# Layer two's attention output: three groups to one output bank and one normalisation, moments of the first queries taken mid-way

**Profile.** One profiled execution on the slowest core, in us unless ns is written; L12 is line 12 of the kernel. 1 busy time (PEld: TensorE's weight loads), 2 busy tenths in 40 slices (PEclk: granted clock), 3 DMA queues, 4 the chain that ended last, 5 costly groups with the idle time before them and its releaser, 6 DMA issues.

```text
span 279.8 us, 9302 instructions; the slowest of 8 cores (270.2 to 279.8 us)
## 1 busy us (share of the span) xinstructions
PE 250.8 (90%) x3713; PEld 166.1 (59%) x3713; DVE 209.0 (75%) x449; ACT 183.9 (66%) x381; POOL 40.4 (14%) x113
## 2 busy tenths in 40 slices
PE   6797878979999998999999999989999899999950
PEld 2473645767998665655756765645665455666630
DVE  6469666665776899998899977986898898774040
ACT  2122046652992777798599388876987877999930
POOL 8710533000002030000000200000000000000000
PEclk9699799995999999999999999997999999999985
DMA  6999999999100002000000000000000000000001
GB/s 123 334 144 110 126 146 248 323 268 204 35 0 2 4 10 32 4 0 2 2 2 4 1 5 2 2 2 0 6 2 4 0 2 2 6 2 2 2 4 46
DMA packets 8896, 15.48 MB, mean 55 GB/s; under 512 B 1175, under 2 KB 7592, under 8 KB 8744
## 3 DMA queue, kind: packets, MB, share of 16 engines
q1 hardware_dynamic: 7120, 13.35, 22.1%
q10 hardware_dynamic: 1728, 1.48, 4.4%
HBM read 10.25 MB, written 1.49 MB: 42 GB/s over the span
## 4 chain that ended last, share of the span: by engine, by line
PE 67%; issue 10%; DMA 9%; DVE 6%; ACT 4%; ACTq 1%; SPq 0%; POOL 0%; DVEq 0%; POOLq 0%
PE s_psum L2078 19%; PE s_psum L2015 13%; PE s_psum L2053 9%; DMA s_keys<-s_pc_k 6%; PE s_psum L2045 4%; DVE s_m_parts L2326 4%; DMA s_hT<-in_ctxT 3%; PE s_psum L2095 3%; PE s_psum L2135 3%; PE s_psum L2145 3%; ACT s_probs L2229 2%; PE s_psum L2167 2%; PE s_psum L2116 2%; PE s_psum L2112 2%; PE s_psum L1961 2%
## 5 line engine op out<-in xcount | busy, mean ns | idle before, releaser
L2326 DVE TENSOR_REDUCE s_m_parts<-s_psum 128x1 f32<-128x512 f32 (+3 forms) x288 | 158.0, 602 | 24.9 <-PE s_psum L2015 22.8
L2229 ACT ACTIVATE s_probs<-s_psum 128x512 f32<-128x512 f32 (+2 forms) x272 | 136.6, 575 | 31.1 <-PE s_psum L2053 20.4
L2078 PE MATMUL s_psum<-s_probs,s_values 128*32 128x128 f32 (+1 forms) x2048 | 74.1, 278 | 0.5 <-issue 0.5
L2015 PE MATMUL s_psum<-s_keys,s_queries 50*128 50x512 bf16 (+2 forms) x320 | 59.1, 341 | 9.2 <-DMA s_keys<-s_pc_k 4.2
L2078 PEld LDWEIGHTS s_psum<-s_probs,s_values 128*32 128x32 f32 (+1 forms) x2048 | 52.4, 110 | 15.7 <-issue 11.2
L2053 PE MATMUL s_psum<-s_queries,s_keys 50*128 50x256 bf16 (+1 forms) x416 | 41.3, 276 | 2.0 <-DVE s_m_parts L2326 1.2
L2015 PEld LDWEIGHTS s_psum<-s_keys,s_queries 50*128 50x128 bf16 (+1 forms) x320 | 18.4, 97 | 28.5 <-issue 8.6
L2053 PEld LDWEIGHTS s_psum<-s_queries,s_keys 50*128 50x128 bf16 (+1 forms) x416 | 14.8, 95 | 19.3 <-issue 6.9
L1826 POOL COPY s_inverse_wide<-s_inverse 128x128 f32<-128x128 f32 x24 | 6.9, 289 | 106.7 <-DVE s_inverse L2341 106.7
L2045 PE MATMUL s_psum<-s_queries,s_keys 99*128 99x128 bf16 (+1 forms) x192 | 17.9, 225 | 1.5 <-issue 1.3
L1817 POOL CAST s_m_pieces<-s_m_all 128x4 bf16<-128x4 f32 x24 | 4.6, 193 | 95.8 <-DVE s_m_all L2335 95.8
(11 more groups left out here) (113 smaller groups left out, 239.3 us busy)
## 6 DMA issues: line engine op xcount, KB each, us to landing
s_keys<-s_kp SPq DMA_DIRECT2D x2, 802.0 KB
s_mask<-in_mask SPq DMA_DIRECT2D x2, 800.5 KB, 19.1
s_w_1q<-in_w_1q SPq DMA_DIRECT2D x2, 640.0 KB, 15.1
s_hT<-in_ctxT SPq DMA_DIRECT2D x1, 1152.0 KB, 11.5
s_keys<-s_pc_k ACTq DMA_DIRECT2D x6, 176.2 KB, 10.3
s_keys<-s_pc_k SPq DMA_DIRECT2D x6, 176.2 KB, 12.7
s_w<-in_w SPq DMA_DIRECT2D x2, 512.0 KB, 23.0
s_keys<-s_kp SPq DMA_DIRECT2D x2, 401.0 KB
```

Of the source, the lines that this page charges most:

```text
L2015: last = mm(ps[:, i * w:(i + 1) * w], q, k, start=True, stop=True)
L2078: last = mm(out_ps[32 * j:32 * j + 32, 0:job.NQ], v, probs[0:r, (FIRST_UNIT[n] + unit) % NPROB, c:c + job.NQ], start=start, stop=stop)
L2229: nc.scalar.activation(probs[0:r, unit % NPROB, 0:c], bank(step)[0:r, 0:c], ACT.Exp, scale=SCALE[job.layer]).then_inc(probs_ready, 1)
L2326: dve.tensor_reduce(largest, bank(step)[:, 0:len(heads) * w].rearrange("p (j k) -> p j k", k=w), AX.X, ALU.max)\
```

**Timings so far.**

| | value |
|---|---|
| time, median of 3 runs | 280.54 us (278.29 to 281.63) |
| the profiled execution's own time | 281.54 us |
| its span, slowest core | 279.8 us (the eight: 270.2 to 279.8) |
| granted TensorE clock, mean of a core | 0.948 to 0.970 |
| TensorE matmul (PE) busy | 250.8 us, 90%, 3713 instructions |
| VectorE (DVE) busy | 209.0 us, 75%, 449 instructions |
| ScalarE (ACT) busy | 183.9 us, 66%, 381 instructions |
| GpSimd (POOL) busy | 40.4 us, 14%, 113 instructions |
| chain that ended last, by engine | PE 67%, issue 10%, DMA 9%, DVE 6%, ACT 4% |

**Task.**

```python
# layer one: 16 heads of depth 16; keys and values from concat([context, x]), mask on the context
attn_out = softmax(where(full_mask, q @ k / DH, -inf)) @ v @ out_w + out_b + latents
x1 = gelu(rmsnorm(attn_out) @ mlp_w1 + mlp_b1) @ mlp_w2 + mlp_b2 + latents
# layer two: 32 heads of depth 8 in 8 groups of 4 (one key/value head per group), 1601 context keys
q, k, v = x1 @ Wq + bq, ctx @ Wk + bk, ctx @ Wv + bv
out = softmax(q @ k / sqrt(8) + mask) @ v @ Wo + bo + x1
y = (out - mean(out)) * rsqrt(var(out) + EPS) * gamma + beta
```

**Change tried.** Three groups of layer two now share one output bank. Group G keeps its 9 value columns at rows 9 * (G % 3) of each 32-row strip, with zeros elsewhere, and the products of groups 0 to 2, 3 to 5, and 6 to 7 add up in the bank; only the last job of such a batch is closed. So there are 6 closes in layer two, where there were 16 (layer one keeps its 8). One denominator matmul picks 12 columns instead of 4, the output weights are laid out for three groups per matmul (12 loads instead of 4), and the values are written by three VectorE instructions per step instead of one. The ring of exponentials has 16 places (12 before). Mean, variance and first multiplication of the first 128 queries are taken by a step of its own, inside the order of steps, and those of the second 128 after the last projection. The string MERGE is written anew throughout; its first line is shown.

```diff
+WIDE = L1.D + 1
+BATCH = 32 // WIDE
+OPENS = [job.layer is L0 or job.G % BATCH == 0 for job in JOBS]
+CLOSES = [job.layer is L0 or job.G % BATCH == BATCH - 1 or job.G == L1.NG - 1 for job in JOBS]
+CLOSE_NO = [sum(CLOSES[:n]) for n in range(NJOBS)]
+NCLOSES = sum(CLOSES)
...
-NPROB = 12
+NPROB = 16
...
-            [x for n in range(NJOBS) for x in PRODUCTS[FIRST_PRODUCT[n]:FIRST_PRODUCT[n + 1]] + [("read", n)]],
-            [(kind, n) for n in range(NJOBS) for kind in ("den", "spread", "proj")],
+            [x for n in range(NJOBS) for x in PRODUCTS[FIRST_PRODUCT[n]:FIRST_PRODUCT[n + 1]] + [("read", n)][0:CLOSES[n]]],
+            [(kind, n) for n in range(NJOBS) if CLOSES[n] for kind in ("den", "spread", "proj")],
...
+    return placed + [("moments", 1), ("stats",)] + [("norm", blk) for blk in range(QB)]
...
-    "AAAABBAABHBBHCCLCBCCCCCDCIDCCCECCECECDEEFCCEDCCCCFCLFECEGEEDEEGCFCDCGCCCECEEFFCDECECEFGCDFFCGECECCEGCECECEGDCFGFFCCGGDCG"
...
+    "AAAAAABBBBHHCCCBCCCLCCDICBCCDCCECECECEDEFCCCEDCCCFFCECECDEEGCEEFDGCCFCECFECGECEGDCECFELCGCCDFCCEGCFECDECEEEGFCCCGDFFCECG"
...
-        w_o1 = sb("w_o1", [P, L1.NG, H], F32)
+        w_o1 = sb("w_o1", [P, -(-L1.NG // BATCH), H], F32)
...
+                        for g in range(BATCH):
+                            pool.memset(values1[:, :, g::BATCH, WIDE * g + L1.D:WIDE * g + WIDE], 1.0).then_inc(cleared, 1)
...
+                        if JOBS[n].layer is L0:
+                            wide, narrow = inverse_wide[:, c % 2], inverse[:, c % 2, 0:4].unsqueeze(2).to_broadcast([P, 4, 32])
+                        else:
+                            held = JOBS[n].G % BATCH + 1
+                            wide = inverse_wide[:, c % 2, :, 0:WIDE * held].rearrange("p j (g r) -> p j g r", r=WIDE)
+                            narrow = inverse[:, c % 2].rearrange("p (j g) -> p j g", g=BATCH)[:, :, 0:held].unsqueeze(3).to_broadcast([P, 4, held, WIDE])
+                        pool.tensor_copy(wide, narrow).then_inc(widened, 1)
...
+                            for g in range(BATCH):
+                                n = len(range(g, L1.NG, BATCH))
+                                sp.dma_start(w_o1[32 * j + WIDE * g:32 * j + WIDE * g + L1.D, 0:n],
+                                             t["w_o1"].rearrange("(g j d) n -> j d g n", j=4, d=L1.D)[j][:, g::BATCH]).then_inc(in_last, 16)
...
-                                pe.wait_ge(v1_done, V1_STEPS)
-                            if n:
-                                pe.wait_ge(out_read, n)
+                                pe.wait_ge(v1_done, BATCH * V1_STEPS)
+                            if n and OPENS[n]:
+                                pe.wait_ge(out_read, CLOSE_NO[n])
...
-                        start, stop = kb == 0, kb == job.layer.NKB - 1
+                        start, stop = OPENS[n] and kb == 0, CLOSES[n] and kb == job.layer.NKB - 1
...
+                        pe.wait_ge(out_read, b + 1)
+                        tile = pick[JOBS[n].layer]
+                        mm(take(step)[:, 0:tile.shape[1]], out_T[:, b % 2, 0:P], tile[:], start=True, stop=True).then_inc(ring_full, 1)
...
+                        mm(take(step)[:, 0:P], inverse_wide[:, b % 2].rearrange("p j r -> p (j r)"), ident[:], start=True, stop=True).then_inc(ring_full, 1)
...
+                        if job.layer is L1 and job.qbs[0] == 1:
+                            pe.wait_ge(y_step[0], 1)
+                        pe.wait_ge(multiplied, b + 1)
...
+                            for G, qb in job.streams:
+                                last = mm(sum1_ps[:, qb * H:(qb + 1) * H], attended[:, b % 2, 0:P], w_o1[:, G // BATCH],
                                           start=False, stop=(G == L1.NG - 1), skip_group_check=True)
...
+                        nc.scalar.copy(out_T[:, b % 2, 0:JOBS[n].NQ], out_ps[:, 0:JOBS[n].NQ]).then_inc(out_read, 1)
...
+                            dve.tensor_tensor(values1[:, kb0:kb0 + kbs, g::BATCH, WIDE * g:WIDE * g + L1.D], new[:, :, g::BATCH],
+                                              bias[:, g::BATCH].unsqueeze(1).to_broadcast([P, kbs, n, L1.D]), ALU.add).then_inc(v1_done, 1)
...
+                            dve.reciprocal(grid(inverse[:, b % 2]), grid(bank(step)[:, 0:4 * BATCH])).then_inc(inverted, 1)
...
+                        dve.tensor_tensor(attended[:, b % 2, 0:P], bank(step)[:, 0:P], out_T[:, b % 2, 0:P], ALU.mult).then_inc(multiplied, 1)
...
+                    if kind == "moments":
+                        blk = a[0]
+                        dve.wait_ge(projected, NCLOSES if blk else CLOSE_NO[N0 + L1.NG])
+                        dve.bn_stats(stats[:, blk], sum1_ps[:, blk * H:(blk + 1) * H]).then_inc(stat_step, 1)
+                        dve.wait_ge(stat_step, 2 * blk + 1)
+                        dve.bn_aggr(mean_var[:, blk], stats[:, blk]).then_inc(stat_step, 1)
+                        dve.wait_ge(stat_step, 2 * blk + 2)
+                        if blk:
+                            dve.tensor_scalar(std[:].unsqueeze(2), mean_var[:, :, 1:2], EPS, None, ALU.add).then_inc(stat_step, 1)
+                        dve.scalar_tensor_tensor(out=y[:, blk], in0=sum1_ps[:, blk * H:(blk + 1) * H], scalar=mean_var[:, blk, 0:1], in1=gamma,
+                                                 op0=ALU.subtract, op1=ALU.mult).then_inc(y_step[blk], 1)
                     if kind == "stats":
-                        dve.wait_ge(projected, NJOBS)
-                        for blk in range(QB):
-                            dve.bn_stats(stats[:, blk], sum1_ps[:, blk * H:(blk + 1) * H]).then_inc(stat_step, 1)
-                        for blk in range(QB):
-                            dve.wait_ge(stat_step, QB)
-                            dve.bn_aggr(mean_var[:, blk], stats[:, blk]).then_inc(stat_step, 1)
-                        dve.wait_ge(stat_step, 2 * QB)
-                        dve.tensor_scalar(std[:].unsqueeze(2), mean_var[:, :, 1:2], EPS, None, ALU.add).then_inc(stat_step, 1)
-
-                        for blk in range(QB):
-                            dve.scalar_tensor_tensor(out=y[:, blk], in0=sum1_ps[:, blk * H:(blk + 1) * H], scalar=mean_var[:, blk, 0:1], in1=gamma,
-                                                     op0=ALU.subtract, op1=ALU.mult).then_inc(y_step[blk], 1)
```

More of the change, by code:

```diff
@@ L156, in lanes @@
             [("tanh", h, fb) for h in range(QB) for fb in range(2)],
-            [x for h in range(QB) for x in [("down", h, o) for o in range(HALVES)] + [("q1", h)]], [("residual", h) for h in range(QB)]]
+            [x for h in range(QB) for x in [("down", h, o) for o in range(HALVES)] + [("q1", h)]], [("residual", h) for h in range(QB)],
+            [("moments", 0)]]
 def order():
@@ L170, in order @@
     assert not any(rest)
-    return placed + [("stats",)] + [("norm", blk) for blk in range(QB)]
+    return placed + [("moments", 1), ("stats",)] + [("norm", blk) for blk in range(QB)]
 MERGE = (
-    "AAAABBAABHBBHCCLCBCCCCCDCIDCCCECCECECDEEFCCEDCCCCFCLFECEGEEDEEGCFCDCGCCCECEEFFCDECECEFGCDFFCGECECCEGCECECEGDCFGFFCCGGDCG"
[L176 to L180, removed]
+    "AAAAAABBBBHHCCCBCCCLCCDICBCCDCCECECECEDEFCCCEDCCCFFCECECDEEGCEEFDGCCFCECFECGECEGDCECFELCGCCDFCCEGCFECDECEEEGFCCCGDFFCECG"
+    "GECCEEGEDECGNFCNDCCNCFCNCIJJEFCCDOOPEPEGQQEIIDFEGRRJCCCERLGCFFGECMCGDEECMCGEECDECFECFEFCECGEEDCMGCEDCGFECFFECEGCECGCEGEN"
+    "CNDSECNCFFDNMCCCDOCEOCEKFCECFEECEPFECDFCCEDFECECECDFECFCQEEFCECEEFDPECFFECGCQEFECDCRCEGCECFECFCDERECGEFCDEFCECCREFDEFCEF"
+    "CMCFECDFCECEEDCEFECMCEDCFFECMCCECFECDFECMGECDCEFCFECEFCEFEEDCFECEFFCSECFCECDCDEFEGECEFCEFECEGCEFCDCEDFECEFCEFECDCEFECEFC"
+    "GEDCFCEEFCECECFECDFCEECEFEDCFECFECDECFEGCECFECEFEDCGECEDFCEFECEFECEFCDFFEEGFTDGEFEGEGEFEGFEFJEFGEFFFGGG")
 PRODUCTS = [("product", n, kb) for n, job in enumerate(JOBS) for kb in range(job.layer.NKB)]
@@ L1620, in short_path @@
         queries1 = sb("queries1", [P, HEADS1 // 2, SQ], BF16)
-        w_o1 = sb("w_o1", [P, L1.NG, H], F32)
+        w_o1 = sb("w_o1", [P, -(-L1.NG // BATCH), H], F32)
         x1_o1 = sb("x1_o1", [P, HALVES, SQ], F32)
         y = sb("y", [P, QB, H], F32)
+        x1 = sb("x1", [P, HALVES, SQ], F32)
+        sb("clear_of_context", [P, 3 * H], F32)
         w_v = sb("w_v", [P, HALVES, H + 2 * KV1], F32)
@@ L1657, in short_path @@
         out_T = sb("out_T", [P, 2, SQ], F32)
-        inverse = sb("inverse", [P, 2, QB * 4], F32)
-        inverse_wide = sb("inverse_wide", [P, 2, QB * 4, 32], F32)
+        inverse = sb("inverse", [P, 2, 4 * BATCH], F32)
+        inverse_wide = sb("inverse_wide", [P, 2, 4, 32], F32)
         attended = sb("attended", [P, 2, SQ], F32)
@@ L1704, in short_path @@
             sem(n) for n in ("in_first", "in_keys", "in_values", "in_context", "in_masks", "in_mask1", "in_w_o0", "in_w_1q", "in_w_2", "in_last")]
-        IN_LAST = 4
+        IN_LAST = 4 * BATCH
         ring_full = sem("ring_full")
@@ L1777, in _ @@
                     make(name + " zero", pool.memset(tile[:], 0.0))
```

(76 more changed lines are left out.)

9 lines of the change are left out of this document (2 added, 7 removed).

**Estimate beforehand.** TensorE was taken to bound layer two, with VectorE close behind. Ten closes (13.5 us) and a shorter end (0.7 us) made 14 us full value; less 2 to 3 us for VectorE, about 12 us net: 268.5 us, range 263.5 to 275.5.

**After the run.** Slower: a run takes 2.1% more time than it did.

The changed kernel takes 286.16 us (median of four runs, 283.86 to 286.45) where the kernel before takes 279.84 (278.29 to 281.63): ratio 1.021, 95% interval 1.012 to 1.029. It is slower, by 1.2 to 2.9%; 268.5 us were forecast. In some executions of these kernels the cores of one die, or of both, ran at a lower granted clock than in the others and the time was some per cent longer; medians and ranges leave such executions out, save for the kernel with half scans, where each of the five was of that kind.

A forecast was written before the change was run, and what follows sets the result against it.

The forecast's parts named there:

- full value: Whole kernel: ten closes' TensorE work plus the shorter end, before VectorE's cap, would gain 14 us.
- net gain: Whole kernel: what remains after VectorE gives back 2 to 3 us, about 12 us, giving 268.5 us.
- ten closes leave and 13.5 us of TensorE work with them: Layer two: ten of sixteen closes go, counted at 1.35 us of TensorE each, 13.5 us.
- the end gets shorter by 0.7 us: End of the kernel: one of two instructions goes in each of three pairs, about 0.7 us.
- TensorE sets the pace: Layer two: TensorE, busy 38.4 and 38.7 us in 40, bounds the span, so removing its work shortens it.
- VectorE takes over: Layer two: VectorE, some 2 us in 40 behind TensorE, caps the gain and gives back 2 to 3 us.
- the larger ring of exponentials: It gives ScalarE more room ahead and works against VectorE's cap; no size given.
- The strongest way to the other side: New order makes TensorE wait at each bank; poorer layer one order gives about 284 us; slower by over 1%: chance 0.03.

The follow-up runs named there:

- the kernel with half scans: Changed kernel in the old order with six closes, layer two's maxima taken over only the first half of each scan's columns: 276.58 us.

**Why the forecast was wrong.**

It said faster by 12 us; the kernel is slower (ratio 1.021, 1.012 to 1.029). The main cause is the new order of steps: it costs 7 to 9 us of the slowest core, since with the old order and all else as changed the kernel took 278.8 us (two runs) and not 286.2. In the new order TensorE waits longer for its banks, and its clock is at half more often and more unevenly among the cores: 2.7 us of the cost are left at equal clock, by an estimate from the clock and span of every core, and the rest goes with the clock. The gain that this eats up was overestimated besides: without the new order the ten closes brought about 3 us, where 14 had been counted as full value and 12 as net gain.

- That ten closes leave and 13.5 us of TensorE work with them: right, and a little more. The three kinds of matmul of a close are busy for 15.1 us less.
- That the end gets shorter by 0.7 us because the first 128 queries' moments are already taken: right, 0.8 us.
- That TensorE sets the pace, so that work that goes away shortens the span: this step failed. A busy share of 97% was read as a bound. With the order of before and only the closes removed (and the larger ring), the kernel took 278.8 us (two runs) beside 281.7, and in 120 us of layer two TensorE's busy time fell from 116.0 to 110.2 us while VectorE and ScalarE got through no more. TensorE was full, but the removed matmuls had stood where it would otherwise have waited for a bank: its weight loads' waits for the two engines grew from 10.9 to 19.5 us. At equal clock 6.4 of 14 us came.
- That VectorE takes over, and gives back 2 to 3 us in waits for the maxima: the size is right for VectorE alone and the sum is wrong. In that same kernel the waits for VectorE grew by 2.5 us in 120 (5.3 to 7.8), but those for ScalarE, for which the sum had no term, grew by 6.1 (5.6 to 11.7). And VectorE is not the main cap: with a third of its work left out in layer two the waits for it shrank, those for ScalarE grew to 13.9, and the span at equal clock changed by 0.8 us.
- That the larger ring of exponentials gives ScalarE more room and works against this: no run has the ring alone. With it in place the waits for ScalarE grew all the same.
- The clock was taken as given: this term was missing. TensorE's granted clock (full is 2.4 GHz, the other level 1.2) averaged 0.958 before and 0.936 after, and half-clock time from 80 us on went from 2.1 to 14.1 us a core. In core 1 of the changed kernel it fell to half at 233.5 us. In the 2.5 us before, TensorE was busy for 1.15, with waits of 0.58, 0.39 and 0.38 us for a bank; ahead of that it had been busy for 6.7 us of 7 and 12.8 of 14, at full clock:

```profile
210.00:224.00 14.00, 12.83 (x248) 7.29 (x241) 10.97 (x22) 12.91 (x28) 0.80 (x4) 1.00 0.02 5
224.00:231.00 7.00, 6.68 (x144) 4.11 (x140) 6.31 (x14) 5.37 (x12) 0.58 (x3) 1.00 0.01 2
231.00:233.50 2.50, 1.15 (x15) 0.43 (x12) 2.02 (x5) 2.50 (x6) 0.00 (x0) 0.99 0.00 0
233.50:240.00 6.50, 6.34 (x72) 3.16 (x76) 4.76 (x10) 4.79 (x13) 0.00 (x0) 0.50 0.00 0
```

  By an estimate from the clock and span of every core the lower clock costs 5.1 us of mean span, and 3.4 more because the slowest of eight cores counts. That TensorE's idle time is the reason is supported by a kernel with 180 filler matmuls: busy for 39 us and more in 40 one core kept the full clock from 120 to 240 us, and only one of the other seven fell anew between 122 and 238 us, for 3.4 us; ahead of and behind that stretch falls remained (10.7 us a core). It took 306.8 us all the same, since the fillers were work on top, 41 us of busy time: TensorE was then busy for 118.4 us of 120.

  The Trainium skill, "TensorE: Matmul & The Clock Gate", section "A second HAM failure mode: psum-queue depth-cycling", tells of a bf16 kernel that cycles through PSUM banks in each iteration: its TensorE idles briefly and often enough for the clock to swing between half and full. The traces here agree: from 120 to 240 us no wait of a weight load in the changed kernel was longer than 1.0 us, and the granted clock went between its two levels.
- The strongest way to the other side named the new order (TensorE waits for VectorE and ScalarE at each bank, the removed matmuls turn into idle time, layer one's order is poorer; 284 us). In the main that is what happened, and slower by over 1% got a chance of 0.03. The waits of TensorE's weight loads for VectorE's maxima were 13.9 us in 120 in the changed kernel, where with six closes in the old order they were 7.8. With the new order used only behind 110 us the kernel took 284.3 us, ratio 1.016 (1.007 to 1.024); with the new order only in front of it, 287.6 (one run). One part of it did not come: the first projection of the second 128 queries shows no wait for the early moments. So the order costs 7 to 9 us: 286.2 beside 278.8, or, each against the kernel before on its own chip, 6.3 us slower beside 2.9 faster; 3.6 of mean span (276.4 beside 272.8), and 2.7 at equal clock (270.8 beside 268.1).

Open is what exactly in the new order's first half loses, how much of either half's loss is the seam between two orders, and whether a third order, written for six closes, would turn the 6.4 us at equal clock into time. That the removed closes by themselves made it slower is not borne out: in the old order they did not.

**What to carry to other kernels.**

An engine that is busy for 97% in a static order is not yet a bound: check which wait would stand at each place where its work is taken out, and for which engine, before counting the removed time as gained. Where a diff rewrites the order of steps beside removing some, forecast it as two changes, and give the rewritten order a real chance of costing more than the removed work brings. On several cores add a term for the clock of the slowest one: with ten closes taken out in the old order the mean granted clock went from 0.955 to 0.944 on the same chip.

**What the runs showed of the hardware.**

- In the changed kernel no wait of a weight load between 120 and 240 us was longer than 1.0 us, and TensorE was busy for 108.8 to 109.6 of the 120; the clock still fell to half on all eight cores in that stretch. Before the change TensorE was busy for 38.4 to 38.8 us in 40 and its clock fell seldom (2.1 us a core from 80 us on).
- The clock differs between cores that run the same program at the same time, 0.904 to 0.962 in one execution, and the spans differ with it by 16 us; the slope over the runs of a kernel is 2 to 3 us for 0.01 of mean clock.
- A 128x128 bf16 matmul of 128 columns, put in 180 times, kept TensorE busy for 0.23 us each time (median), beside 97 ns for its weights; the clock was full for 120 us on core 5, and the kernel took 20.7 us more than without them.
